# Last LSTM chunk with transposed gates, cell and state: one product per gate

## The edit

In steps 20 to 31 the weights are the stationary operand and the state the moving one, so that each gate comes out transposed (features on partitions) in a tile of its own. The cell is transposed once, before step 20, and the state comes out in the form that hT wants: the transpose and the copy of each step are gone. A step has four float32 products of 128 columns, in the order f, i, g, o, and four tanh of 128 columns whose bias holds the LSTM's bias; the tanh of g waits for the product of o as well. The x parts are computed for two steps at once (12 products of 256 columns) into three banks, and two sets of three banks alternate. The unread products are two after each step, and 36 ahead of step 20. The order of the VectorE work changes too: combine of a coming part stands ahead of a step's own operations (both halves of steps 22 and 23 ahead of step 20, the first half of 24 to 27 ahead of step 21 and its second half ahead of step 22, and likewise at 25 and 26 for 28 to 31).

```diff
@@ -163,6 +163,7 @@
         oq_hi, oq_lo, _ = [keep(n, s, d) for n, s, d in [
             ("oq_hi", [P, 3, N], F32R), ("oq_lo", [P, 3, N], F32R), ("lstm_rest", [P, 640], F32)]]
         state2 = keep("state2", [P, P])
+        cell_t = state2
         cell = keep("cell", [P, P])
         gact = keep("gact", [P, 4, P])
         uv = keep("uv", [P, 2, P])
...
@@ -193,6 +194,16 @@
 
 
         HT, XT = TP, BC
+
+
+        def gate_at(s, g, steps_in=1):
+
+            first, second, both = ((GV[0], GV[1], GV[2]), (Z, TP, Y))[(s - TAIL[0]) // 2 % 2]
+            bank, at = {1: (first, 0), 0: (second, 0), 3: (both, 0), 2: (both, 2 * P)}[g]
+            at += s % 2 * P
+            return bank[:, at:at + steps_in * P]
+
+        GATES = (1, 0, 3, 2)
 
         wall_raw, = layer([("wall_raw", [P, E * WCOL], F32)])
         (wall, hrow, tok, xg, xg_hi, xg_lo, silu0, h0, hT_hi, hT_lo, ysb) = layer([
...
@@ -618,28 +629,50 @@
             def keep_awake(products):
 
                 for _ in range(products):
-                    pe.matmul(GV[0][:, :], xs_hi[:, 0, 0:P], wx_hi[:], start=True, stop=True)
-
-            keep_awake(24)
+                    pe.matmul(GV[3][:, :], wx_hi[:, 0:P], wx_hi[:], start=True, stop=True)
+
+            def gate_inputs(s):
+
+                p = PART_OF[s]
+                at = slice((s - PARTS[p][1]) * P, (s - PARTS[p][1] + 2) * P)
+                if s == PARTS[p][1]:
+                    pe.wait_ge(turned_lo, TURN["x", p] + 1)
+                need(pe, gate_done, 4 * (s - TAIL[0] - 2))
+                for g in GATES:
+                    to, hi, lo = gate_at(s, g, 2), wx_hi[:, block_of(g, P)], wx_lo[:, block_of(g, P)]
+                    pe.matmul(to, hi, xs_hi[:, p % 2, at], start=(g != 2), stop=False, skip_group_check=True)
+                    pe.matmul(to, hi, xs_lo[:, p % 2, at], start=False, stop=False, skip_group_check=True)
+                    pe.matmul(to, lo, xs_hi[:, p % 2, at], start=False, stop=False, skip_group_check=True)
+
+            def gate_states(s):
+
+                pe.wait_ge(slot_done, s + 1)
+                for g in GATES:
+                    m = pe.matmul(gate_at(s, g), prm("Wh")[:, block_of(g, P)], hT[:, block_of(s, P)], start=False,
+                                  stop=(s % 2 == 1 and g != 3), skip_group_check=True)
+                    if g != 3:
+                        m.then_inc(zt_mm, 1)
+
+            pe.wait_ge(cell_done, TAIL[0] + 1)
+            pe.transpose(XT[:, 0:P], cell[:], ident).then_inc(h_turned, 1)
+            keep_awake(36)
             turn_x1(TAIL_PARTS[TAIL[0]])
-            lstm_inputs(TAIL[0])
+            gate_inputs(TAIL[0])
             for s in TAIL:
-                lstm_state(s)
-                if s == S - 1:
+                gate_states(s)
+                if s + 2 in TAIL_PARTS:
+                    turn_x1(TAIL_PARTS[s + 2])
+                if s % 2 == 1 and s < S - 1:
+                    gate_inputs(s + 1)
+                if s < S - 1:
+                    keep_awake(2)
+                else:
 
                     pe.wait_ge(l1q_done, 1)
                     for n in range(9):
                         last = pe.transpose(GV[n // 4][:, n % 4 * P:(n % 4 + 1) * P],
                                             l1_q[:, n * P:(n + 1) * P], ident)
                     last.then_inc(l1T_mm, 1)
-                else:
-                    if s + 1 in TAIL_PARTS:
-                        turn_x1(TAIL_PARTS[s + 1])
-                    lstm_inputs(s + 1)
-                    keep_awake(5)
-                turn_state(s)
-                if s < S - 1:
-                    keep_awake(2)
 
             spread = [0]
 
...
@@ -940,7 +973,10 @@
                 act.wait_ge(turned, TURN["x", p] + 1)
                 if p == 0:
                     act.wait_ge(rows_zeroed[2], 16 * len(ZERO3_PIECES))
-                need(act, z_mm, PARTS[p - 1][1] if p else 0)
+                if p and PARTS[p - 1][1] <= TAIL[0]:
+                    act.wait_ge(z_mm, PARTS[p - 1][1])
+                elif p:
+                    act.wait_ge(zt_mm, 3 * (PARTS[p - 1][1] - 2 - TAIL[0]) + 1)
                 nc.scalar.copy(xs_hi[:, p % 2, 0:steps_in * P], XT[:, 0:steps_in * P])
                 nc.scalar.copy(xT[:, s0 * P:(s0 + steps_in) * P], XT[:, 0:steps_in * P]).then_inc(turned_hi, 1)
 
...
@@ -968,7 +1004,8 @@
 
             def cell_tanh(s):
                 act.wait_ge(cell_done, s + 2)
-                nc.scalar.activation(tcell[:], cell[:], ACT.Tanh, scale=0.5).then_inc(tcell_done, 1)
+                at = cell_t if s in TAIL else cell
+                nc.scalar.activation(tcell[:], at[:], ACT.Tanh, scale=0.5).then_inc(tcell_done, 1)
 
             high_rows(0)
             for n in range(SLOTS):
...
@@ -991,12 +1028,18 @@
                 if 2 <= n < NTT + 2:
                     keep_y(n - 2)
 
+            def gate_tanh(s):
+                for k, g in enumerate(GATES):
+                    act.wait_ge(zt_mm, 3 * (s - TAIL[0]) + min(k, 2) + 1)
+                    nc.scalar.activation(gact[:, g, :], gate_at(s, g), ACT.Tanh, scale=0.5,
+                                         bias=prm("blT")[:, g:g + 1]).then_inc(gate_done, 1)
+
             high_x1(TAIL_PARTS[TAIL[0]])
             for s in TAIL:
-                gates(s)
-                if s + 1 in TAIL_PARTS:
-                    high_x1(TAIL_PARTS[s + 1])
+                gate_tanh(s)
                 cell_tanh(s)
+                if s + 2 in TAIL_PARTS:
+                    high_x1(TAIL_PARTS[s + 2])
             act.wait_ge(l1T_mm, 1)
             for b in range(3):
                 nc.scalar.copy(l1_hi[:, 4 * b:min(4 * b + 4, 9), :].rearrange("p n d -> p (n d)"),
...
@@ -1360,6 +1403,7 @@
 
             def lstm_parts():
                 dve.wait_ge(late_in, 16)
+                dve.tensor_scalar(prm("blT")[:, 0:3], prm("blT")[:, 0:3], 0.5, None, ALU.mult)
                 dve.tensor_scalar(prm("Wh")[:, 0:3 * P], prm("Wh")[:, 0:3 * P], 0.5, None, ALU.mult).then_inc(wh_halved, 1)
                 dve.wait_ge(wx_in, 48)
                 dve.tensor_scalar(xacc[:, 3 * P:], xacc[:, 3 * P:], 2.0, None, ALU.mult).then_inc(wx_scaled, 1)
...
@@ -1476,18 +1520,41 @@
                     if at == n:
                         combine(p, k)
 
+            def step_t(s):
+
+                k = s - TAIL[0]
+                for ahead, halves in ((3, (0,)), (2, (1,))):
+                    if s + ahead in TAIL_PARTS and s + ahead > TAIL[0] + 2:
+                        combine(TAIL_PARTS[s + ahead], halves[0])
+                if s == TAIL[0]:
+                    combine(TAIL_PARTS[s + 2], 0)
+                    combine(TAIL_PARTS[s + 2], 1)
+                dve.wait_ge(gate_done, 4 * k + 1)
+                dve.scalar_tensor_tensor(out=uv[:, 1, :], in0=gact[:, 1, :], scalar=1.0, in1=cell_t[:],
+                                         op0=ALU.add, op1=ALU.mult).then_inc(uv_done, 1)
+                dve.wait_ge(gate_done, 4 * k + 3)
+                dve.scalar_tensor_tensor(out=uv[:, 0, :], in0=gact[:, 0, :], scalar=1.0, in1=gact[:, 3, :],
+                                         op0=ALU.add, op1=ALU.mult).then_inc(uv_done, 1)
+                dve.wait_ge(uv_done, 2 * s + 2)
+                dve.scalar_tensor_tensor(out=cell_t[:], in0=uv[:, 1, :], scalar=0.5, in1=uv[:, 0, :],
+                                         op0=ALU.mult, op1=ALU.add).then_inc(cell_done, 1)
+                dve.wait_ge(tcell_done, s + 1)
+                dve.scalar_tensor_tensor(out=hT[:, block_of(s + 1, P)], in0=gact[:, 2, :], scalar=1.0, in1=tcell[:],
+                                         op0=ALU.add, op1=ALU.mult).then_inc(slot_done, 1)
+                if s % BS == BS - 1:
+                    dve.wait_ge(slot_done, s + 2)
+                    dve.tensor_reduce(maxima[:, block_of(s // BS, 1)], hT[:, (s - 3) * P + P:(s + 1) * P + P], X, ALU.max,
+                                      apply_absolute_value=True).then_inc(part_max, 1)
+                if s + 2 in TAIL_PARTS:
+                    low_x1(TAIL_PARTS[s + 2])
+
+            dve.wait_ge(h_turned, TAIL[0] + 1)
+            link(dve, dve.tensor_copy(cell_t[:], XT[:, 0:P]))
             combine(TAIL_PARTS[TAIL[0]], 0)
             combine(TAIL_PARTS[TAIL[0]], 1)
             low_x1(TAIL_PARTS[TAIL[0]])
             for s in TAIL[:-BS]:
-                state_parts(s)
-                if s + 1 in TAIL_PARTS:
-                    low_x1(TAIL_PARTS[s + 1])
-                state(s)
-                keep_state(s)
-                if s + 2 in TAIL_PARTS:
-                    combine(TAIL_PARTS[s + 2], 0)
-                    combine(TAIL_PARTS[s + 2], 1)
+                step_t(s)
 
             raw = l1_raw.rearrange("p (g k) -> p g k", k=32)
             qv = l1_q.rearrange("p (g k) -> p g k", k=32)
...
@@ -1496,9 +1563,7 @@
             link(dve, dve.tensor_scalar(wscale[:, 0, :], wscale[:, 0, :], 1.0 / 7.0, TINY, ALU.mult, ALU.max))
```

(12 more changed lines are left out.)

## What the kernel has to compute

```python
# L0: x = x + L0_ffn(L0_cond(x))           mixture of experts, 2 of 8 per token
# L1: x = x + L1_ffn(L1_cond(x, cond))     LSTM, then a quantised gated FFN
# L2, L3: another FFN; another recurrence and mixture of experts
def _L1_cond_ref(x, h0, Wx, Wh, b):
    c0 = jnp.zeros_like(h0)
    xW = jnp.einsum('ntd,dk->tnk', x, Wx) + b
    def step(carry, xw_t):
        prev_h, prev_c = carry
        a = xw_t + prev_h @ Wh
        i = jax.nn.sigmoid(a[:, :Hdim])
        f = jax.nn.sigmoid(a[:, Hdim:2 * Hdim])
        o = jax.nn.sigmoid(a[:, 2 * Hdim:3 * Hdim])
        g = jnp.tanh(a[:, 3 * Hdim:])
        next_c = f * prev_c + i * g
        next_h = o * jnp.tanh(next_c)
        return ((next_h, next_c), next_h)
```

## Baseline

| | |
|---|---|
| time, median of 3 | 898.62 us (893.33 to 899.58) |
| the profiled execution | 894.31 us, span 892.4 us |
| busy share of the span | TensorE 70%, VectorE 67%, ScalarE 50%, GpSimd 33% |
| mean granted TensorE clock | 0.866 of full speed |
| the last chunk's steps | 321 to 391 us of the span |

### Profiler output for the unedited kernel

One profiled execution on the slowest core, in us unless ns is written; L12 is line 12 of the kernel. 1 busy time (PEld: TensorE's weight loads), 2 busy tenths in 40 slices (PEclk: granted clock), 3 DMA queues, 4 the chain that ended last, 5 costly groups with the idle time before them and its releaser, 6 DMA issues.

```text
span 892.4 us, 12605 instructions
## 1 busy us (share of the span) xinstructions
PE 624.5 (70%) x3376; PEld 496.1 (56%) x3376; DVE 597.4 (67%) x1456; ACT 446.7 (50%) x976; POOL 298.6 (33%) x285
## 2 busy tenths in 40 slices
PE   6468999999999877769600005676556879899950
PEld 5458987788777644447400003555445657777740
DVE  6777776667676523557869696787863576777742
ACT  4644665456555412138583557756334446565630
POOL 0777651004500072000058100125755424250624
PEclk9998999999999999989855558977666789999985
DMA  9938432113311120000000004001101224343521
GB/s 337 318 118 302 142 97 58 34 44 93 85 36 28 25 73 21 0 1 0 0 0 0 1 0 141 1 12 36 62 30 44 74 66 116 102 122 93 140 70 57
DMA packets 69041, 66.48 MB, mean 74 GB/s; under 512 B 8434, under 2 KB 58610, under 8 KB 68980
## 3 DMA queue, kind: packets, MB, share of 16 engines
q1 hardware_dynamic: 60788, 48.79, 17.7%
q0 software_dynamic: 8192, 16.92, 6.6%
HBM read 31.69 MB, written 33.99 MB: 74 GB/s over the span
## 4 chain that ended last, share of the span: by engine, by line
PE 48%; DVE 25%; ACT 13%; issue 8%; DMA 3%; POOL 2%; SPq 0%; DVEq 0%; POOLq 0%; ACTq 0%
PE bank L565 3%; PE bank L585 3%; PE bank L553 3%; PE bank L499 3%; PE bank L544 3%; PE bank L836 3%; PE bank L546 2%; PE bank L545 2%; PE bank L500 2%; PE bank L501 2%; PE bank L621 2%; ACT gate_s L1036 2%; DVE gate_s L1595 2%; DMA xg<-xrows 2%; PE bank L578 2%
## 5 line engine op out<-in xcount | busy, mean ns | idle before, releaser
L1871 POOL DMA_INDIRECT hrow<-yrows,idx x64 | 61.0, 953 | 173.9 <-DMA yrows<-ysb 155.3
L1914 POOL DMA_INDIRECT hsrow<-yrows,idx x64 | 60.5, 945 | 100.4 <-DMA yrows<-ysb 82.1
L1859 POOL DMA_INDIRECT xrows<-hrow,idx x64 | 65.9, 1030 | 40.9 <-DVE idx L1278 21.7
L565 PE MATMUL bank<-wall,hT_hi 128*128 (+1 forms) x255 | 78.7, 343 | 0.4 <-DVE ysb L1402 0.4
L836 PE MATMUL bank<-wall,hT_hi 128*128 x184 | 67.4, 366 | 16.0 <-DVE hT_lo L1780 11.3
L1903 POOL DMA_INDIRECT xrows<-hsrow,idx x64 | 62.6, 979 | 43.0 <-DVE idx L1278 22.6
L651 PE MATMUL bank<-con,tiny 128*1 128x128 f32 x5 | 1.9, 372 | 94.9 <-DVE tiny L1524 94.9
L1391 DVE SCALAR_TENSOR_TENSOR h<-bank,xg,silu 128x352 f32<-128x352 f32 x85 | 49.5, 582 | 23.8 <-PE bank L546 12.2
L1775 DVE TENSOR_TENSOR h<-bank,gelu 128x256 f32<-128x256 f32 x92 | 38.9, 423 | 35.8 <-ACT gelu L1179 31.0
L544 PE MATMUL bank<-wall,xg_hi 128*128 x170 | 59.8, 352 | 4.3 <-DVE xg_lo L1377 4.3
L950 ACT ACTIVATE silu<-bank,xg 128x352 f32<-128x352 f32 x85 | 47.3, 557 | 25.2 <-PE bank L546 24.6
(11 more groups left out here) (314 smaller groups left out, 2040.5 us busy)
## 6 DMA issues: line engine op xcount, KB each, us to landing
yrows<-ysb SPq DMA_DIRECT2D x177, 64.0 KB
xrows<-zeros SPq DMA_DIRECT2D x9, 792.0 KB, 7.5
xg<-xrows SPq DMA_DIRECT2D x20, 256.0 KB
xg<-xrows SPq DMA_DIRECT2D x19, 264.0 KB
wall_raw<-in_w_up SPq DMA_DIRECT2D x8, 352.0 KB, 9.9
xrows<-zeros SPq DMA_DIRECT2D x4, 680.0 KB, 5.0
tok<-in_x SPq DMA_DIRECT2D x4, 512.0 KB, 8.1
wall_raw<-in_w SPq DMA_DIRECT2D x2, 1024.0 KB, 6.8
```

The lines of the kernel that those rows point to most:

```text
L565: last = pe.matmul(y, hT_hi[0:rows, n % 2, at], weights(n, rows, DOWN0 + 2 * P * c, 2 * P), start=(c == 0), stop=(c == 2))
L1859: nc.gpsimd.indirect_dma_start(out=xrows[c], out_offset=bass.IndirectOffsetOnAxis(ap=idx[:, k, s:s + 1], axis=0), in_=hrow[:, s, :], in_of ...
L1871: nc.gpsimd.indirect_dma_start(out=yg[:, k, s - STEP0[c], :], out_offset=None, in_=yrows[c], in_offset=bass.IndirectOffsetOnAxis(ap=idx[:, ...
L1914: nc.gpsimd.indirect_dma_start(out=yg3[:, k, s - 8 * c, :], out_offset=None, in_=yrows3[c], in_offset=bass.IndirectOffsetOnAxis(ap=idx[:, ...
```

## Forecast, written ahead of the run

Steps 20 to 31 were taken as one chain through TensorE, ScalarE and VectorE. Gains of 6 us and 13 less 2 made 17; less 3 for the clock left 14 to 15: 884 us, 876 to 893 in 8 of 10 cases.

## On the chip

Run time went down by 2.7%.

The kernel after takes 873.95 us (median of 4, 868.85 to 876.42) against 898.30 us before (median of 4, 893.33 to 899.58). The ratio is 0.973, with a 95% interval of 0.967 to 0.979: faster by 24 us, with 19 to 29 inside the interval. The profiled execution took 875.44 us.

What follows compares the result with a forecast made beforehand.

Steps and rivals of the forecast that it cites:

- The ordinary step: Steps 20 to 31: a step's chain of gate products, tanh, cell and new state takes about 2.9 us after the change.
- odd steps: Steps 20 to 31: TensorE has more to do in every second step, with 12 products for two steps, about 3.3 us.
- The old period: Steps 20 to 31 before the change: a step takes 4.8 us, read as 387.12 - 382.30.
- the last eight steps: Steps 24 to 31: each gains 1.6 us, 13 us, less 2 for other VectorE work.
- the sum for step 24: Steps 20 to 23: step 24 comes at about 343 us instead of 348.9, a gain of 6 us.
- The 2 us for the work besides the steps: Last eight steps: combines and the second layer's weight work on VectorE, which finds less idle time, take back 2 us.
- The mean of 3.2 us: Steps 20 to 31 after the change: 3.2 us a step taken on average, from about 2.9 and, in odd steps, 3.3.
- The clock: Part of the stretch: TensorE's clock falls in longer gaps with only two unread products in them, at a cost of 3 us.
- the strongest way to no gain: Clock at half nearly all through the stretch: steps average about 4.9 us, kernel ends at 899 us; no separate chance given.
- The gathers: Step 21: VectorE stands still until 333.5 us for gathers of steps 24 to 27; step 22 starts near 336, not 334.8.

## Looking back

### Why the prediction had the direction right and the size wrong

I forecast 884 us (876 to 893), 14 to 15 us faster; it was 873.95 us, 24 us faster, just below the range. The twelve steps of the last chunk account for 22.2 us: from the first transpose of the x part of step 20 to the maximum after step 31 it was 71.63 us before and 49.39 us after, in one profile of each. The x part is what makes the coming steps' inputs: combining the gathered rows with x, turning them, and splitting them in two. A period is the time from one step's state product to the next step's.

**The main cause.** The chain of a step lost the transpose and the copy of the state and their wait in TensorE's queue, and the x part of a coming group of steps left the chain. An ordinary step fell from 4.82 to 2.93 us, 1.49 of the 1.89 us behind the cell's tanh. The periods before steps 24 and 28 had been 9.29 us each; the one before step 28 fell to 3.37. The kernel before with the x part early and two unread products instead of five needed 61.15 us for the stretch. So 10.5 us of the 22.2 are a matter of order and queue, and 11.8 came only with the transposed layout and what belongs to it. No run takes that rest apart. In the timelines it is mainly the transpose and the copy: with the short queue the way from the cell's tanh to the next product was still 1.20 us, and it is 0.38 in the kernel after.

**The ordinary step: right, but for the odd ones.** I forecast about 2.9 us from the products, the last tanh that matters, the cell and the state, and it is 2.93. For odd steps I forecast 3.3 us, bound by TensorE, and took 3.2 on average. That did not happen: the period with the 12 products between steps 25 and 26 is 2.93 us too, as these products fit beneath the tanh and the cell.

**The old period: the step that failed.** I said that the last eight steps gain 1.6 us each, 13 us less 2. That rests on 4.8 us for every old step, read from a single ordinary one. The old steps 24 to 31 took 391.20 - 348.93 = 42.3 us, 5.3 each, since the period before step 28 was 9.29 us. Its x part was combined, turned, copied and split in a row, at a falling clock. I had left that period out, though the sum for step 24 used a start (348.9) that contains the other one. The new steps 24 to 31 took 25.3 us, where I had 27.6. The 2 us for the work besides the steps were right in size: the three longer periods (3.37, 3.70 and 3.59 us) cost 1.9 us more than ordinary ones, 1.4 of it by weight work on VectorE. The mean of 3.2 us was 0.3 too long. The gain of the eight steps is 16.9 us instead of 11; 3.9 us of the difference are the old steps, the rest is the mean of the new ones. Two kernels show the price of the x part: moved early in the kernel before, that period fell by 4.4 us; put back late in the kernel after, it rose by 5.3 us and the stretch by 3.7.

**The clock: a charge that was not due.** This is the second term that failed. I took off 3 us for a lower clock after the change, with only two unread products in the gaps. The clock did fall, once: VectorE waited 6.8 us for the gathers and TensorE stood idle for 7.2 us, 0.50 was granted from 334 to 340 us, and the products of steps 22 and 23 took about 2 us instead of 1.16. The two periods took 7.55 us. But the sum up to step 24 already had 7 us for them, so no more than 0.6 us was left for a charge on top. From 341 us to the end of the steps it was 1.00. Without any unread product in the steps, the stretch grew by only 0.9 us and a step stayed at 2.94 us. So the strongest way to no gain that I had named, a clock at half nearly all through, did not come about.

**The gathers: right.** I forecast that VectorE would stand still until 333.5 for the rows of steps 24 to 27, with step 22 near 336 and step 24 near 343. It stood until 331.9, step 22 began at 334.70 and step 24 at 342.25, in an execution in which the last of these gathers was issued 1.7 us earlier (329.32 against 330.99). Up to step 24 the stretch lost 5.3 us, against 6 forecast. In all I had 6 + 11 - 3 = 14 us, and the stretch gave 5.3 + 16.9 = 22.2.

**One product per gate** pays by its overlap, but not by much. From the start of the state's product to the cell's tanh it was 2.64 us before and is 2.24 after. With every tanh held until all four products were done it was 2.77, and a step took 3.45 us instead of 2.93: four tanh of 128 columns, which took 1.14 us one after the other, cost more than one of 512 (0.60) unless the products cover them. The Trainium skill, page "VectorE: DVE Perf Modes", section on the TRN2 errata, gives ScalarE reading PSUM 172 cycles and one more for each column, at 1.2 GHz. From that I estimate 570 ns for 512 columns and 250 for 128. The trace agrees that a quarter of the columns takes more than a quarter of the time; it has 597 and, with a bias for each partition, 367, and the measurement decides.

**The transpose that is gone.** The Trainium skill, page "TensorE: Matmul & The Clock Gate", part 4, says that the output of a transpose goes to PSUM and needs a copy after it. The trace of before agrees: in an ordinary step a transpose of 0.27 us was followed by a copy of 0.29.

**Left open.** The medians differ by 24.4 us and the stretch by 22.2. The part of the span behind the stretch took 500.4 to 506.5 us in eight profiles of kernels that are alike there, less where the clock from 160 to 200 us behind the stretch was full (500.4 to 503.1) than where it was 0.76 to 0.84 (502.6 to 506.5). The profile of before is of the first kind and that of after of the second, so this part hides some of the gain in the profiles. What decides that clock, no run shows.

### What to carry to other kernels

Take the old time of a loop from its two ends in the trace, not from one clean period times the count. The exceptional periods, here 9.29 us against 4.82, can hide a good part of what a reordering earns. In a recurrence, choose the operand order so that a step's result already has the form that the next step reads: a transpose between steps costs its own time, the copy out of PSUM and its wait behind whatever fills TensorE's queue.

### What the runs showed of the hardware that I had not expected

TensorE's clock stayed at its full level (1.00 granted, 2.4 GHz) from 356 to 367 us with 5.26 us of recorded matmul time in 11 us, in the kernel after without unread products. In the kernel before with two unread products instead of five it was 0.59 on average from 319 to 329 us although TensorE was recorded busy for 7.88 of 10 us; there the clock had fallen by 320.87 us, behind two short waits (3.09 us for gathers, 1.20 us for the split of x), and at the lower level the products themselves take longer: the first input product of a step took 0.79 us there and 0.50 at the full level.

Two small savings in the kernel before, 3.7 and 3.2 us of the stretch when made alone, gave 10.5 us together. The clock rows point to the reason: with the queue shortened alone, 0.76 was granted from 361 to 369 us, around the x part of step 28; with both, 1.00 from 348 to 366 us.
